# Expert weights' low parts on three engines, and the slot table at other tiles

### What is the reference?

```python
logits = x @ router_w + router_b
topv, topi = jax.lax.top_k(logits, K)            # K = 4 of E = 16
topw = jax.nn.softmax(topv, axis=-1)
gu = jnp.einsum('th,ehf->tef', x, gate_up_proj) + gate_up_bias
gate = jnp.minimum(gu[..., ::2], LIMIT)
up = jnp.clip(gu[..., 1::2], -LIMIT, LIMIT)
act = (up + 1.0) * gate * jax.nn.sigmoid(gate * ALPHA)
expert_out = jnp.einsum('tei,eih->teh', act, down_proj) + down_bias
out = jnp.einsum('te,teh->th', scores, expert_out)
```

### Which lines change?

GpSimd subtracts for the low parts of the late experts: the second half of gate and up at even steps, all of down at odd steps. For that, ScalarE scales the raw weights in place after making the high part. VectorE keeps the first half of gate and up. The two new counts use semaphores of the bank that the attention used, which stand at 6 and 1. The slot table is made at steps 15 to 18, and its copy in DRAM is issued at steps 69 to 76; the copy of the weights' table is issued at steps 2 to 9. Both tables are loaded for the next stage at step 79 instead of step 68. In the code TILES is 80 and IDX is 8.

```diff
+            late_scaled = bank.named("flagged"); late_low = bank.named("counted")
+            SCALED, LOWED = bank.level["flagged"], bank.level["counted"]
+            HALF = GU // 2
+
+            def pool_part(e, i, part):
+                t = (route.raw_parts(e)[i % 2] if part is None else route.part(e, part))
+                return t[:, HALF:GU] if i % 2 == 0 else t
...
-                        if isinstance(i, int) and i == 9:
+                        if isinstance(i, int) and 2 <= i < 10:
+                            if i == 2:
+                                sp.wait_ge(tables_stored, 16)
+                            n = i - 2
+                            sp.dma_start(next_weights[...], by_unit(weights_dram)(n)).then_inc(tables_moved, 16)
+                        if isinstance(i, int) and i == TILES - 4 - IDX:
                             sp.wait_ge(slot_step, 5)
                             sp.dma_start(slots_dram[:, :], slot[:].rearrange("p t k -> p (t k)")).then_inc(tables_stored, 16)
-                        if isinstance(i, int) and 10 <= i < 18:
-                            if i == 10:
+                        if isinstance(i, int) and TILES - 3 - IDX <= i < TILES + 5 - IDX:
+                            if i == TILES - 3 - IDX:
                                 sp.wait_ge(tables_stored, 32)
-                            n = i - 10
+                            n = i - (TILES - 3 - IDX)
                             sp.dma_start(next_slots[...], by_unit(slots_dram)(n)).then_inc(tables_moved, 16)
-                            sp.dma_start(next_weights[...], by_unit(weights_dram)(n)).then_inc(tables_moved, 16)
 
                         if isinstance(i, int) and i >= TILES - 4 - IDX:
-                            if i == TILES - 4 - IDX:
+                            if i == TILES - 1:
                                 sp.wait_ge(tables_moved, 256)
                             ahead.load(sp, i - (TILES - 4 - IDX))
...
+                        e = late_expert(i)
+                        if e is not None:
+                            pool.wait_ge(late_scaled, SCALED + i + 3)
+                            nc.gpsimd.tensor_tensor(pool_part(e, i, 1 + 2 * (i % 2)), pool_part(e, i, None), pool_part(e, i, 2 * (i % 2)), ALU.subtract).then_inc(late_low, 1)
...
-                        if i == 1:
+                        if i == 15:
...
-                        if i == 3:
+                        if i == 16:
...
-                        if i == 5:
+                        if i == 17:
...
-                        if i == 7:
+                        if i == 18:
...
                         e = late_expert(i)
-                        if e is not None:
+                        if e is not None and i % 2 == 0:
                             dve.wait_ge(e_high, i + 3)
-                            part = 1 + 2 * (i % 2)
-                            nc.vector.scalar_tensor_tensor(route.part(e, part), route.raw_parts(e)[i % 2], WS, route.part(e, part - 1), ALU.mult, ALU.subtract).then_inc(e_low, 1)
+                            nc.vector.scalar_tensor_tensor(route.part(e, 1)[:, 0:HALF], route.raw_parts(e)[0][:, 0:HALF], WS, route.part(e, 0)[:, 0:HALF],
+                                                           ALU.mult, ALU.subtract).then_inc(e_low, 1)
...
                             nc.scalar.activation(route.part(e, 2 * (i % 2)), route.raw_parts(e)[i % 2], ACT.Copy, scale=WS).then_inc(e_high, 1)
+                            act.wait_ge(e_high, i + 3)
+                            raw = pool_part(e, i, None)
+                            nc.scalar.activation(raw, raw, ACT.Copy, scale=WS).then_inc(late_scaled, 1)
...
-                            act.wait_ge(e_low, i + 3)
+                            act.wait_ge(late_low, LOWED + i + 3)
                             if i % 2 == 0:
+                                act.wait_ge(e_low, (i + 2) // 2 + 1)
...
-                                pe.wait_ge(e_low, 2 * (i - EARLY) + 2)
+                                pe.wait_ge(e_low, i - EARLY + 1)
+                                pe.wait_ge(late_low, LOWED + 2 * (i - EARLY) + 2)
...
-        if part == 0:
+        if part == 11:
             sp.dma_start(self.slots[:].rearrange("p t k -> p (t k)"), self.slots_view).then_inc(self.loaded, 16)
             sp.dma_start(self.wts[:].rearrange("p t k -> p (t k)"), self.weights_view).then_inc(self.loaded, 16)
```

More of the change, by code:

```diff
@@ L57, in __init__ @@
         self.nc, self.life, self.tag, self.sems, self.next = nc, life, tag, {}, 0
+        self.level = {}
     def named(self, name):
@@ L188, in attention @@
         counted = sem("counted")
+        if routing:
+            bank.level = {"flagged": 6, "counted": 1}
         scale = DH ** -0.5
@@ L1582, in step @@
                             sp.dma_start(y_dram[bass.ds((i - 2) * R, R), :].rearrange("(p h) d -> p h d", h=2), yout[:, b]).then_inc(stored[b], 16)
-                        if isinstance(i, int) and i == 9:
+                        if isinstance(i, int) and 2 <= i < 10:
+                            if i == 2:
+                                sp.wait_ge(tables_stored, 16)
+                            n = i - 2
+                            sp.dma_start(next_weights[16 * n:16 * n + 16, :].rearrange("b (h g k) -> b h g k", h=2, k=K), by_unit(weights_dram)(n)).then_inc(tables_moved, 16)
+                        if isinstance(i, int) and i == TILES - 4 - IDX:
                             sp.wait_ge(slot_step, 5)
                             sp.dma_start(slots_dram[:, :], slot[:].rearrange("p t k -> p (t k)")).then_inc(tables_stored, 16)
-                        if isinstance(i, int) and 10 <= i < 18:
-                            if i == 10:
+                        if isinstance(i, int) and TILES - 3 - IDX <= i < TILES + 5 - IDX:
+                            if i == TILES - 3 - IDX:
                                 sp.wait_ge(tables_stored, 32)
-                            n = i - 10
+                            n = i - (TILES - 3 - IDX)
                             sp.dma_start(next_slots[16 * n:16 * n + 16, :].rearrange("b (h g k) -> b h g k", h=2, k=K), by_unit(slots_dram)(n)).then_inc(tables_moved, 16)
-                            sp.dma_start(next_weights[16 * n:16 * n + 16, :].rearrange("b (h g k) -> b h g k", h=2, k=K), by_unit(weights_dram)(n)).then_inc(tables_moved, 16)
                         if isinstance(i, int) and i >= TILES - 4 - IDX:
-                            if i == TILES - 4 - IDX:
+                            if i == TILES - 1:
                                 sp.wait_ge(tables_moved, 256)
```

### What does the profiler show before the change?

How to read it: one execution, slowest core, us unless ns; L and a number is a source line. 1 busy time by engine, 2 the same in 40 slices (tenths; PEclk the granted TensorE clock), 3 DMA queues, 4 the chain that set the end, 5 groups by cost and what they waited for, 6 DMA issues and landing times. The chain is left out here.

```text
span 1416.9 us, 34843 instructions
## 1 busy us (share of the span) xinstructions
PE 1127.2 (80%) x10915; PEld 854.1 (60%) x10916; DVE 984.1 (69%) x2344; ACT 728.9 (51%) x1395; POOL 809.7 (57%) x917
## 2 busy tenths in 40 slices
PE   5777989999971189899999995454888888739997
PEld 3455666666641177799999994333666666515554
DVE  7855778888741199788888886466878887424553
ACT  3577666676760145445555552213656666614552
POOL 4445356657566456677777763557777761015563
PEclk8998999999995599999999997666999999969999
DMA  7443452332110246654334363453585552022221
GB/s 207 110 121 98 111 92 73 90 77 58 51 31 24 73 146 177 97 130 128 119 120 121 118 166 104 120 127 86 151 206 153 145 137 64 29 67 75 89 74 61
DMA packets 139526, 149.66 MB, mean 106 GB/s; under 512 B 39888, under 2 KB 114640, under 8 KB 139352
## 3 DMA queue, kind: packets, MB, share of 16 engines
q1 hardware_dynamic: 112672, 97.51, 24.2%
q0 software_dynamic: 17920, 37.84, 11.3%
q10 hardware_dynamic: 8800, 12.59, 3.2%
HBM read 83.90 MB, written 38.40 MB: 86 GB/s over the span
## 5 line engine op out<-in xcount | busy, mean ns | idle before, releaser
L582 ACT ACTIVATE l_pt<-l_ps_t 128x512 f32<-128x512 f32 (+1 forms) x512 | 244.8, 493 | 208.3 <-PE l_ps_t L1300 199.8
L925 DVE TENSOR_REDUCE l_mx<-l_ps_s 128x2 f32<-128x512 f32 (+1 forms) x512 | 276.5, 550 | 98.8 <-PE l_ps_s L1178 93.3
L1781 PE MATMUL cp_ps_g<-cp_xt,ro_wexp 128*128 128x256 f16 x1920 | 230.6, 278 | 9.1 <-ACT cp_xt L1711 8.1
L1781 PEld LDWEIGHTS cp_ps_g<-cp_xt,ro_wexp 128*128 x1920 | 187.8, 100 | 34.7 <-issue 10.6
L1617 POOL DMA_INDIRECT cp_rows<-moe_rows,cp_now x160 | 163.4, 1021 | 71.3 <-DVE cp_now L1670 34.8
L464 POOL DMA_INDIRECT l_picked<-expert_rows,ah_slots x128 | 134.0, 1047 | 46.8 <-issue 38.7
L535 POOL DMA_INDIRECT row_tokens<-l_token_id,ro_pos x128 | 125.9, 983 | 42.5 <-issue 42.5
L1622 POOL TENSOR_TENSOR cp_a_lo<-cp_act_f,cp_a_hi 128x512 f16<-128x512 f32 x80 | 93.5, 1169 | 64.7 <-ACT cp_a_hi L1750 62.0
L1742 ACT ACTIVATE cp_sg<-cp_gate 128x512 f32<-128x512 f32 x80 | 50.4, 630 | 142.5 <-DVE cp_gate L1676 142.5
L1178 PE MATMUL l_ps_s<-ro_wexp 96*128 96x256 f16 x512 | 103.1, 285 | 22.4 <-DVE l_mx L925 10.1
L1792 PE MATMUL cp_ps_y<-ro_wexp,cp_a_hi 128*128 x640 | 110.0, 274 | 3.1 <-POOL cp_a_lo L1622 2.4
(11 more groups left out here) (271 smaller groups left out, 2793.7 us busy)
## 6 DMA issues: line engine op xcount, KB each, us to landing
expert_rows<-cp_yout SPq DMA_DIRECT2D x80, 256.0 KB, 2.0
x<-l_yout SPq DMA_DIRECT2D x64, 128.0 KB
ro_wexp<-l_nat SPq DMA_DIRECT2D x96, 64.0 KB
ro_wexp<-l_nat SPq DMA_DIRECT2D x48, 128.0 KB
l_ks<-l_nat SPq DMA_DIRECT2D x96, 64.0 KB
l_qs<-l_nat SPq DMA_DIRECT2D x48, 128.0 KB
ro_raw<-in_gate_up ACTq DMA_DIRECT2D x10, 512.0 KB, 6.4
l_cin<-in_ctxT SPq DMA_DIRECT2D x16, 256.0 KB, 4.1
```

The source lines that it names most:

```text
L582: nc.scalar.activation(pt[:, h % 8], ps_t[:, at % 2, :, 0:span], ACT.Exp).then_inc(exp_done, 1)
L925: nc.vector.reduce_max(mx[:, n % 2, :, 8 * (k % 2) + k // 2], ps_s[:, at % 2, :, 0:span], AX_X).then_inc(max_done, 1)
L1781: last = nc.tensor.matmul(ps_g[:, b, m], route.wexp[:, bass.ds(e, 1), cols:cols + P].rearrange("p o n -> p (o n)"), xt[:, b, part, c], sta ...
```

### What were the times without the change?

| what | value |
|---|---|
| median of 3 runs | 1423.29 us (1418.61 to 1424.11) |
| profiled execution, its own time | 1418.75 us |
| its span | 1416.9 us |
| PE / DVE / ACT / POOL busy in the span | 80% / 69% / 51% / 57% |
| last low part of an expert starts (L1690) | 572.3 us |
| tiles that DVE has taken in by 615 us | 22 |
| slot table on DVE, five operations (L1644 to L1656) | 0.22 + 3.12 + 2.79 + 2.14 + 0.92 = 9.2 us |
| DVE copy of a tile's row numbers (L1670) | 452 ns mean in 490 to 615 us |

### What did the forecast say?

The prediction took VectorE to bound the first tiles, then GpSimd after the change. Winning 7 to 8 us there, with tiles 15 to 18 cancelling and 1 us lost at the end, gave some 7 us under 1423.3: 1416.5 us, range 1408 to 1425.

### Faster or slower?

New time over old: 1.0089, so slower.

| | before | after |
|---|---|---|
| median | 1423.29 us | 1435.99 us (1428.05 to 1440.35) |
| profiled execution, its own time | 1418.75 us | 1428.05 us |
| its span | 1416.9 us | 1426.2 us |

The ratio is 1.0089, with an interval of 1.0057 to 1.012. The forecast was 1416.5 us, in a range of 1408 to 1425.

A forecast was written before the change was run, and what follows sets the result against it.

The forecast's parts named there:

- That VectorE sets the pace of the first tiles: In the first 19 of 80 expert tiles VectorE is the limit, busy 9.86 of 10 us.
- The work moved: VectorE loses eight subtractions of 1219 ns and eight of 684, regains eight of 684: 9.8 us less; GpSimd gets 16 at 1198 ns.
- ScalarE's extra scaling: ScalarE's extra 0.6 us a tile was to stay off the path.
- that a tile would take 5.0 us, limited by GpSimd: Tiles 0 to 13 go from 5.5 to about 5.0 us each as the limit passes to GpSimd, winning 7 to 8 us.
- The starting point: Before the change, tiles 0 to 13 were taken to need 5.5 us each.
- 1 us for the slots' copies in the last tiles: At the end, slot moves beside the next stage's loads, with DMA share already 0.80, were to cost 1 us.
- That the table's 9.2 us at tiles 15 to 18 and the end of the stall there cancel: Tiles 15 to 18: about 44 us with the table against 43 now; a softer stall around 580 to 600 us offsets it.
- The strongest way to the other side: Late slot moves cause two 5 us stalls, GpSimd and VectorE slow each other early: 1431 us; slower by over 0.5%: chance 0.12.

### Why was the prediction wrong?

In this part "the count" is VectorE's count of the tiles just before the tile loop, the first stretch goes from there to the write-out of tile 25, and the last stretch from the write-out of tile 69 to that of tile 79.

**That VectorE sets the pace of the first tiles: right.** Between 560 and 570 us it is busy 9.86 of 10 us before, and 9.93 after, where part of the busy time is waiting, as told below.

**The work moved was sized right.** The forecast had VectorE's remaining halves at 684 ns and GpSimd's subtractions at 1198 ns; they took 682 and 1188 ns. ScalarE's extra scaling was not the limit, as forecast: with the scaling as long as in the full change, and only GpSimd's operation cut, tiles 0 to 12 took 4.58 us each.

**The step that failed: that a tile would take 5.0 us, limited by GpSimd, so that 7 to 8 us are won over tiles 0 to 13.** It added up each engine's durations as if the two did not touch (GpSimd's terms add up to 4.7 us, and were taken as 5.0). VectorE's copies and products on SBUF waited for GpSimd's subtractions: in 490 to 615 us the row-number copy went from 452 to 1001 ns and the product `up`·`gate` from 692 to 1084 ns. With only the slot table and its copies moved, every subtraction stays on VectorE; against that kernel the full change lengthens the copies by 8.7 us in all (23 of them from 485 to 615 us: 19.8 against 11.1 us) and the products by 8.6 us (22 times 392 ns), while 9.8 us of subtraction are saved. One more wait came from the chain itself: TensorE waited 5.2 us in one place for GpSimd's last low part, and VectorE then 2.8 us for TensorE. Together these are about 10 of the 12.0 us between the two kernels' first stretches. Tiles 0 to 12 took 5.66 us each. With GpSimd's operation cut to 32 of its 512 columns, from 1188 to 596 ns, they took 4.58 us each, and the whole kernel 1417.9 us. The split of the subtractions alone, with the table where it was, took 1427.7 against 1421.6 us (ratio 1.003, from 1.0005 to 1.0055), so nothing of the 7 to 8 us came from the split.

**The starting point was off too.** The forecast had 5.5 us a tile before; tiles 0 to 12 took 63.2 us, or 5.27 each. With only the table's part moved away they took 59.7 us, or 4.98 each. So the 5.0 us that the forecast expected of the whole change in these tiles is what the table's move brings alone, with nothing split.

**A term mis-sized: 1 us for the slots' copies in the last tiles.** They cost 8.0 us. The last stretch took 39.0 us before and 47.1 after, with 12.4 us of waits for stores. With the same copies in 512-byte pieces it was 39.2 us, and the kernel 8 us faster than the full change. The warning was in the profile before: the stall at 580 us, with a DMA share of 0.86, stood where such copies ran, and the last tiles already had a share of 0.80.

**That the table's 9.2 us at tiles 15 to 18 and the end of the stall there cancel: about right.** From the write-out of tile 12 to that of tile 20 went 41.8 us before and 42.2 after: the table, 7.9 us long there, came where the stall had been. What the forecast did not price by itself is the move of the table out of tiles 1 to 7. With all subtractions on VectorE tile 12 is written out 6.5 us sooner after the count (101.3 to 94.8 us), with the split only about 2 us (105.7 to 103.4). In the first stretch the split alone costs 5.1 us and the table's move alone gains 8.8, but together they cost 3.3 us. A likely reason, which no run isolates, is that table operations and the waits for GpSimd partly take each other's place: with the table in the first tiles the copies took 666 ns in the mean, and 865 ns without it. For the whole kernel the two parts alone measured 6 us more and 1.5 us less (the latter within the noise), and the two together 12.7 us more.

**The strongest way to the other side, 1431 us, is what came, at 1436 us.** It named late stalls like those at 580 us and the two engines slowing each other; each was there, and the second, which was given nothing in the likeliest sum, cost VectorE more time (17 us) than the split took off it (9.8 us).

**The main cause** is thus in two parts: small-piece copies beside the last tiles' gathers and stores, 8 us, and GpSimd's subtractions holding up VectorE, with TensorE's one wait for the last of them: 5.1 us in the first stretch with the split alone, and 12.0 us when the full change is set against the kernel with only the table moved (166.8 against 154.8 us). The table's earlier gain of 8.8 us pays for part of them. That it is the width of GpSimd's subtractions that costs is shown by cutting it, which took the first stretch from 166.8 to 152.9 us. That the two engines wait for a port of SBUF, and not for something else that both use, is inferred from which operations wait and when they end; no run here had a GpSimd operation that only writes SBUF.

### What carries over to other kernels?

Work moved from a full VectorE to GpSimd is not free when both work on SBUF: price it as GpSimd's duration laid over VectorE's copies and two-input SBUF operations, not as a separate column, and look for operations that already wait, such as a copy that takes 0.16 us at its shortest and 0.45 us in the mean. Copies of 16-byte pieces are to be counted by pieces, not by KB, and put where no store or gather is waited for. When two moves are bundled, run each alone and both together: one of these changed nothing measurable, and neither showed the loss of the two together.

### What did the runs show that was not expected?

A copy of 2 numbers per partition, 0.16 us by itself, took 2.63 us while two GpSimd subtractions followed each other. It started 0.3 us before the first, beside the end of a gather on GpSimd, and ended only with the second: it came through neither before them, nor between them, nor beside them. The same 8 KB from DRAM to DRAM landed in 10.3 us in pieces of 16 bytes and in 3.3 us in pieces of 512 bytes, and 256 KB stores beside them in 6.8 and 3.2 us.
